# Where the last two value projections of a windowed attention layer stand in the program order

### Which function is being tuned?

```python
def _forward(x, encoder_out, norm_w, Wq, Wkv, Wqf, Wkf, Wwin, Wout):
    xn = rmsnorm(x, norm_w)
    q = (xn @ Wq).reshape(B, T_dec, H, hd)
    kv = (encoder_out @ Wkv).reshape(B, T_enc, 2, H, hd)
    ...
    linear_out = (linear_out / (normalizer + EPS_DEN)).reshape(B, T_dec, D_MODEL)
    kv_win = (xn @ Wwin).reshape(B, T_dec, 2, H, hd)
    k_win, v_win = (kv_win[:, :, 0], kv_win[:, :, 1])
    scores = jnp.einsum('bthd,bshd->bhts', q, k_win) * (1.0 / math.sqrt(hd))
    allowed = (j <= i) & (j >= i - WINDOW)          # WINDOW = 64
    probs = jax.nn.softmax(jnp.where(allowed, scores, ...), axis=-1)
    window_out = jnp.einsum('bhts,bshd->bthd', probs, v_win).reshape(B, T_dec, D_MODEL)
    return residual + jnp.concatenate([linear_out, window_out], axis=-1) @ Wout
```

### What does the change do?

The tokens `("vals", 4)` and `("vals", 5)`, the last two blocks of values, no longer stand right behind the `qk` and `middle` tokens of the second half. They stand behind the windowed layer's first two `scores` tokens, in front of the third unit's first `ring` token. Between the old place and the new one lie the eight `ring` tokens of the first two units, two `row` tokens and the two `scores` tokens.

```diff
-    order += tag(2, [t for u in range(4) for t in unit_tokens(u, (1,))] + vals[2 + FULL:])
+    order += tag(2, [t for u in range(4) for t in unit_tokens(u, (1,))])
     ring1, main1 = attention_tokens(window_ring_jobs, window_steps, 2, LAG1, 8, 4)
     outs = lambda g: [t for i in range(FULL * g, FULL * g + FULL) for t in (("mix", i), ("out", i))]
-    main = tag(2, main1)
+    begun = main1.index(("scores", 1, 1, 0, 0)) + 1
+    main = tag(2, main1[:begun] + vals[2 + FULL:] + main1[begun:])
     order += tag(2, ring1)
```

### What does the profiler show before the change?

One profiled execution on the slowest core, in us unless ns is written; L12 is line 12 of the kernel. 1 busy time (PEld: TensorE's weight loads), 2 busy tenths in 40 slices (PEclk: granted clock), 3 DMA queues, 4 the chain that ended last, 5 costly groups with the idle time before them and its releaser, 6 DMA issues.

```text
span 373.6 us, 7606 instructions; the slowest of 8 cores (369.2 to 373.6 us)
## 1 busy us (share of the span) xinstructions
PE 343.4 (92%) x2861; PEld 235.3 (63%) x2861; DVE 243.3 (65%) x557; ACT 201.1 (54%) x349; POOL 126.2 (34%) x197
## 2 busy tenths in 40 slices
PE   5998899998999999899999978999889999989995
PEld 1556444444444444459887765777657878878994
DVE  5467888877898996118566755673228693497841
ACT  1372066568776667984344469647326444345460
POOL 4465001204452444111303555539403200233560
PEclk9999899999999999999999999999999998999999
DMA  7449999670000000000008999444840000000000
GB/s 227 133 64 123 127 129 114 204 264 0 2 3 0 2 2 1 2 2 4 1 2 89 105 112 111 143 160 168 273 178 2 0 2 1 3 0 2 0 30 28
DMA packets 16345, 26.24 MB, mean 70 GB/s; under 512 B 2538, under 2 KB 11690, under 8 KB 15538
## 3 DMA queue, kind: packets, MB, share of 16 engines
q1 hardware_dynamic: 16246, 25.76, 35.7%
q10 hardware_dynamic: 64, 0.01, 0.0%
HBM read 16.49 MB, written 0.53 MB: 46 GB/s over the span
## 4 chain that ended last, share of the span: by engine, by line
PE 73%; DVE 12%; ACT 7%; issue 4%; DMA 2%; POOL 2%; POOLq 0%; DVEq 0%; ACTq 0%
PE banks L824 11%; PE banks L800 9%; PE banks L763 7%; PE banks L266 7%; PE banks L737 4%; PE banks L303 4%; PE banks L1234 4%; DVE nmx_causal L1067 3%; PE banks L754 3%; PE banks L761 3%; PE banks L1900 2%; PE banks L2203 2%; PE banks L849 2%; DMA qs_window<-parts_window 2%; PE banks L835 2%
## 5 line engine op out<-in xcount | busy, mean ns | idle before, releaser
L1067 DVE TENSOR_REDUCE nmx_causal<-banks 128x1 f32<-128x512 f32 (+5 forms) x136 | 80.5, 633 | 13.2 <-PE banks L763 12.9
L951 ACT ACTIVATE probs_causal<-banks 128x640 f32<-128x640 f32 (+3 forms) x84 | 64.6, 798 | 22.1 <-PE banks L800 21.8
L763 PE MATMUL banks<-ks_causal,qs_causal 96*128 96x512 bf16 (+6 forms) x176 | 50.4, 336 | 1.5 <-DVE nmx_causal L1067 0.6
L800 PE MATMUL banks<-qs_causal,ks_causal 97*128 97x256 bf16 (+4 forms) x256 | 41.2, 270 | 1.2 <-ACT probs_causal L951 1.0
L824 PE MATMUL banks<-probs_causal,v_causal 128*17 128x256 f32 (+4 forms) x512 | 39.0, 377 | 1.4 <-ACT oT_causal L962 1.2
L671 POOL TENSOR_SCALAR_AFFINE_SELECT probs_causal<-probs_causal 128x512 f32<-128x512 f32 (+3 forms) x24 | 13.2, 549 | 71.6 <-ACT probs_causal L951 71.5
L800 PEld LDWEIGHTS banks<-qs_causal,ks_causal 97*128 97x128 bf16 (+1 forms) x256 | 21.9, 100 | 14.4 <-ACT probs_causal L951 5.8
L763 PEld LDWEIGHTS banks<-ks_causal,qs_causal 96*128 96x128 bf16 (+1 forms) x176 | 15.7, 100 | 19.4 <-DVE nmx_causal L1067 10.7
L671 POOL TENSOR_SCALAR_AFFINE_SELECT probs_window<-probs_window 128x512 f32<-128x512 f32 (+1 forms) x40 | 21.5, 547 | 18.4 <-ACT probs_window L951 16.7
L893 ACT ACTIVATE qs_causal<-banks 1x512 bf16<-1x512 f32 (+1 forms) x20 | 10.4, 542 | 26.5 <-PE banks L775 26.2
L1067 DVE TENSOR_REDUCE nmx_window<-banks 128x2 f32<-128x384 f32 x32 | 17.4, 557 | 9.9 <-PE banks L763 9.2
(11 more groups left out here) (259 smaller groups left out, 746.1 us busy)
## 6 DMA issues: line engine op xcount, KB each, us to landing
ks_causal<-parts_causal SPq DMA_DIRECT2D x24, 137.6 KB
fs_weighted<-in_fside SPq DMA_DIRECT2D x4, 616.0 KB, 3.7
raw_ff<-in_L_xattn_w SPq DMA_DIRECT2D x2, 1024.0 KB, 8.4
qs_causal<-parts_causal SPq DMA_DIRECT2D x24, 72.0 KB
qs_window<-parts_window SPq DMA_DIRECT2D x24, 64.0 KB, 4.9
ks_window<-parts_window SPq DMA_DIRECT2D x12, 99.2 KB
xk_causal<-in_x_keys SPq DMA_DIRECT2D x2, 512.0 KB, 4.7
wk_folded<-in_L_xattn_wk SPq DMA_DIRECT2D x1, 1024.0 KB, 7.0
```

Source lines behind the costliest of these rows:

```text
L763: ins = pe.matmul(bk[base:base + rows, c:c + m], qs[q][0:KR, h, query:query + rows], ks[q][0:KR, h, key:key + m], start=cover is None, sto ...
L800: ins = pe.matmul(banks[0:nk, at + side, o:o + n], ks[q][0:kr, 2 * pair + side, key:key + nk], qs[q][0:kr, 2 * pair + side, q0:q0 + n], st ...
L951: ins = act.activation(dst, src, ACT.Exp, scale=DH ** -0.5)
L1067: dve.tensor_reduce(dst, src, AX.X, ALU.max, negate=True).then_inc(ring.done["v"], 1)
```

### How fast was the old version?

| | before |
|---|---|
| time, median of 3 runs | 375.34 us |
| time of the profiled execution | 375.29 us |
| its span on the slowest core | 373.6 us |
| spans of the 8 cores | 369.2 to 373.6 us |
| TensorE matmul busy | 343.4 us (92%) |
| VectorE busy | 243.3 us (65%) |
| ScalarE busy | 201.1 us (54%) |
| GpSimd busy | 126.2 us (34%) |
| granted TensorE clock, core 0 | 0.988 |
| chain that ended last, by engine | PE 73%, DVE 12%, ACT 7%, issue 4%, DMA 2%, POOL 2% |

### Did it help?

The edit cost 0.68% of the run time.

The kernel became slower by 0.68%: 377.81 us (median of 20 runs) against 375.21 us for the kernel before (20 runs on the same chips), ratio 1.0068 with a 95% interval of 1.0056 to 1.0080. That is 2.6 us by the medians. The forecast was 375.5 us with a range up to 377.0 us.

A forecast was written before the change was run, and what follows sets the result against it. Besides TensorE, VectorE and then a DMA were taken to bound the kernel around the change. No saving plus 0.0 to 0.3 us, with the setup up to about 1 us either way, gave 375.5 us, range 374.2 to 377.0 us.

The forecast's parts named there:

- VectorE holds the start of the maxima: Before the first maxima: VectorE splits queries and keys until 212.68 us; row matmuls at 214.84 already waited 0.30 us for it.
- nothing up to the second score would start earlier: Up to the end of the two scores at 218.16 us: no earlier start, though the values' 1.73 us leave TensorE there.
- the values would fill TensorE's wait for the third unit's stack: Values fill TensorE's 1.57 us gap from 218.16 us; third unit's first maxima job about 0.16, perhaps 0.3 us later.
- the idle time would only change its place: TensorE's idle time is moved from 218 to about 211 us, not removed.
- the sum "plus 0.0 to 0.3 us": Whole kernel: no saving from moving the values, plus 0.0 to 0.3 us.
- the other term, the third layer's setup: Setup moves back 3.5 units of the plan, changing evictions that share three banks with maxima jobs; about 1 us either way.
- the strongest way to the other side: New hole at 211 to 213 us lowers the granted clock; one slice at 0.8 costs 1.9 us, time 377.3 us.

### Why was the prediction wrong?

The change moves the projection of two value blocks (1.73 us of TensorE) from ahead of VectorE's first maxima to behind the first two scores of the local attention. A line elsewhere, which places the third layer's setup (its key and value projections, four products on GpSimd made from them, and the matmuls V that use these) by the time of the last value block, moved that setup later with it. The kernel took 377.81 us instead of 375.21 us; the forecast was 375.5 us.

What the prediction had right: that VectorE holds the start of the maxima (it began 10.45 us after the first value block, 10.49 us before), that nothing up to the second score would start earlier, that the values would fill TensorE's wait for the third unit's stack, and that the idle time would only change its place, from 218 us to the front of the maxima (a wait of 1.48 us, the hole in what follows). On a core that kept its clock the third unit started 17.53 us after the first value block, against 17.67 us before. With the values moved and the setup left in place the kernel took 375.19 us against 375.07 us, ratio 1.0004 (0.9994 to 1.0015), as the sum "plus 0.0 to 0.3 us" had it. That this number held was in part luck: the hole brought the clock down on all eight cores there and the median core took 0.7 us longer; only the slowest core, which sets the kernel's time, did not.

The step that failed is the other term, the third layer's setup: "this removes no work, but it changes which evictions share the three banks with the maxima jobs, worth up to about 1 us either way". The forecast put it at nothing, as a guess of either sign about TensorE's banks, and GpSimd was not looked at. The main cause of the measured 2.6 us is this moved setup. Moved alone, with the values at their old place, it made the kernel 0.36% slower (ratio 1.0022 to 1.0050), 1.35 us by the ratio. After the change the stage from the first exponential of the local attention to the third layer's last products with V took 91.54 us instead of 90.45 us on a core at full clock (core 1), and about as much on each of the other cores whose clock did not fall in it. GpSimd had no gap there before: masks of the local attention and four products of 1.2 us each, one behind another from 248 to 264 us. Moved later, the products leave it idle for 2.94 us and then stand ahead of the last masks, for which TensorE waits. With only GpSimd's products and V late the stage took the same 91.57 us, and TensorE's wait for the masks alone was 1.07 us. The masks at 261.91 us start only when the product of 1.23 us at 260.73 us is done. The page "TensorE: Matmul & The Clock Gate" of the Trainium skill (section "Architectural detail") says that GpSimd's queue is strictly first in, first out, on each of its processors. By that rule a mask cannot pass a product, and the trace agrees.

The second part of the cause is the clock. The prediction named the hole at 211 to 213 us and the clock behind it as the strongest way to the other side, priced at 1.9 us, and left it out of its sum. The mechanism was right: the hole did bring the clock down, on 5 of 8 cores after the change and on all 8 with the values moved and the setup left in place, and six idle matmuls in the hole kept it up on all. Between 214 and 217.2 us core 5 ran at a granted clock of 0.50, 1.2 GHz. The same page of the Trainium skill (Part 1, on the clock gate) gives an idle and a busy level, 1.2 and 2.4 GHz, and this trace shows these two. The size was not: on core 5 this half clock cost 1.16 us (from the first value block to the first exponential 22.84 us, against 21.68 us on core 1 at full clock), and with the setup left in place the slowest core's time did not show it. What the prediction did not see is a second fall, between 272 and 278 us, on 3 of 8 cores, each time on eight matmuls of an output projection, which took 3.65 us instead of 1.97 us. V no longer stands ahead of TensorE's waits at 266 to 272 us; with V put back no core fell there. In 17 of 18 executions of the full change the slowest core had a mean clock of 0.984 or 0.985; in the profile such a core had three half clocks (near 40, 213 and 272 us), where the slowest core before had two. Filling the hole in the full change took the loss from 0.68% to 0.44% (ratio 1.0027 to 1.0060), and putting V back alone took it to 0.47% (1.0033 to 1.0061).

The sum as measured: about 1.1 us for GpSimd's late products, on all cores, and about 1.5 us for half clocks on the slowest core (2.6 - 1.1). The second number is a difference, not a measurement of its own; one more half clock in the output projection cost 1.7 us on core 5. Why the half clock near 213 us by itself did not lengthen the slowest core is not shown by a run made for it. The record points one way: with the values moved and the setup left in place the slowest cores had two half clocks, near 40 and 214 us, the slowest core before had two as well, near 40 and 306 us, and the slowest core's mean clock stayed at 0.988 to 0.991. One fall seems to have taken the other's place. Open too is why the clock fell near 272 us on some cores and not on others: V's place made it likelier (7 of 32 cores in the profiles, against 1 of 32), but does not decide it.

### What carries over to other kernels?

Before moving one step in a planned order, look for what is placed relative to it, on every engine: here the step itself was free, and what was tied to it cost 1.1 us on an engine that is busy 34% of the whole span but without a gap in the stage. When a gap of TensorE is only moved, the work has the same length but the clock may not, so check the granted clock of each core where the gap now lies. With a metric of the slowest of eight cores, a loss that hits some of them counts when it meets other ones on the same core.

### What did the runs show of the hardware?

A wait of TensorE of about 1.5 us (1.48 us on core 0) was followed by half clock on 5 of 8 cores after the change, and on all 8 with the setup left in place; on core 5 TensorE was busy 1.52 us in the 3.00 us from 211 us, and the granted clock was 0.50 behind it. The length of the wait does not decide it: before the change TensorE's wait for the third unit's stack was 0.76 to 1.67 us on six cores, with no half clock behind it, and 1.84 and 1.89 us on the two cores whose clock fell near 220 us; with the setup moved alone a wait of 2.15 us was followed by one and a wait of 2.16 us was not. Six idle matmuls (1.47 us) in the hole kept the clock at full there on all eight cores without delaying the maxima, which still began 10.45 us after the first value block.

A half clock costs what TensorE's work then is: 0.7 to 1.2 us on the five cores whose clock fell near 213 us, among small matmuls with waits (1.16 us on core 5), and 1.68 us in the eight matmuls of the output projection (3.65 against 1.97 us).
